# One dequantised block a unit, activations in the fifth unit, and prologue loads issued in steps

**Profile.** One profiled execution on the slowest core, in us unless ns is written; L12 is line 12 of the kernel. 1 busy time (PEld: TensorE's weight loads), 2 busy tenths in 40 slices (PEclk: granted clock), 3 DMA queues, 4 the chain that ended last, 5 costly groups with the idle time before them and its releaser, 6 DMA issues. The chain is left out here.

```text
span 598.4 us, 8440 instructions
## 1 busy us (share of the span) xinstructions
PE 549.1 (92%) x3113; PEld 476.3 (80%) x3113; DVE 357.4 (60%) x701; ACT 265.7 (44%) x712; POOL 138.5 (23%) x199
## 2 busy tenths in 40 slices
PE   7879889999969999989999449999999999999997
PEld 6769878988958888978879448787778887888885
DVE  4666598976678976699865249956744431311112
ACT  3645466763556763557644125766333321111110
POOL 1001445541445541455511413311000000000000
PEclk9989989999979999999999859999989999999999
DMA  9966966845757844746724911350443300300001
GB/s 233 266 238 261 346 229 233 291 160 184 253 212 228 292 135 180 255 167 230 246 89 175 346 59 36 111 170 1 156 126 108 95 15 0 141 0 1 0 1 70
DMA packets 38550, 94.87 MB, mean 159 GB/s; under 512 B 4392, under 2 KB 14650, under 8 KB 36078
## 3 DMA queue, kind: packets, MB, share of 16 engines
q1 hardware_dynamic: 32494, 53.83, 27.7%
q10 hardware_dynamic: 2160, 23.59, 11.3%
q0 software_dynamic: 3856, 16.91, 7.9%
HBM read 75.32 MB, written 19.07 MB: 158 GB/s over the span
## 5 line engine op out<-in xcount | busy, mean ns | idle before, releaser
L516 POOL TENSOR_SCALAR probs<-probs,rsums 128x256 f32<-128x256 f32 x128 | 62.5, 502 | 162.5 <-DVE rsums L892 162.5
L1136 PE MATMUL ps_ring<-pT,v_sb 128*96 128x512 f32 x192 | 53.6, 417 | 32.1 <-DVE pT L937 32.1
L1047 PE MATMUL ps_ring<-hT,wqT 128*128 128x256 f32 x576 | 79.1, 291 | 1.1 <-DVE wqT L745 1.1
L1047 PEld LDWEIGHTS ps_ring<-hT,wqT 128*128 128x128 f32 x576 | 74.4, 197 | 2.6 <-DVE wqT L745 1.3
L1149 PE MATMUL ps_ring<-woT,oT 128*128 128x512 f32 x288 | 72.9, 398 | 0.0
L1018 PE MATMUL ps_ring<-x2T,wgu 128*128 128x512 f32 (+1 forms) x288 | 68.0, 390 | 1.3 <-DVE wgu L838 1.3
L1136 PEld LDWEIGHTS ps_ring<-pT,v_sb 128*96 128x96 f32 x192 | 30.8, 169 | 45.6 <-issue 21.9
L1149 PEld LDWEIGHTS ps_ring<-woT,oT 128*128 128x128 f32 x288 | 54.8, 193 | 12.5 <-DVE qT L746 0.2
L1018 PEld LDWEIGHTS ps_ring<-x2T,wgu 128*128 128x128 f32 (+1 forms) x288 | 53.1, 186 | 13.2 <-issue 1.5
L635 ACT ACTIVATE oT<-ps_ring 32x128 fp32r<-32x128 f32 x96 | 25.6, 267 | 83.7 <-PE ps_ring L1136 83.0
L646 ACT ACTIVATE probs<-ps_scores,negmax 128x256 f32<-128x256 f32 x128 | 58.4, 468 | 8.2 <-DVE negmax L887 8.2
(11 more groups left out here) (115 smaller groups left out, 905.8 us busy)
## 6 DMA issues: line engine op xcount, KB each, us to landing
woT<-wo_scratch ACTq DMA_DIRECT2D x15, 1536.0 KB, 7.7
wo_scratch<-woT SPq DMA_DIRECT2D x4, 1536.0 KB, 6.4
wgu_scratch<-dq_q SPq DMA_DIRECT2D x16, 344.0 KB, 4.3
st_gu<-wgu_scratch SPq DMA_DIRECT2D x20, 256.0 KB, 4.4
wo_raw<-in_L_xattn_Wo_dram SPq DMA_DIRECT2D x1, 3072.0 KB, 16.3
dq_q<-_L_ffn_gate_qweight_dram SPq DMA_DIRECT2D x8, 344.0 KB, 4.3
dq_q<-in_L_ffn_up_qweight_dram SPq DMA_DIRECT2D x8, 344.0 KB, 4.1
dq_q<-_L_ffn_down_qweight_dram SPq DMA_DIRECT2D x10, 256.0 KB, 3.2
```

Of the source, the lines that this page charges most:

```text
L516: op = nc.gpsimd.tensor_scalar(probs[:, u % 2, h], probs[:, u % 2, h], rsums[:, u % 2, h:h + 1], 1.0, ALU.mult, ALU.mult)
L1047: op = nc.tensor.matmul(dst, stationary(a, c), moving(b, c), start=(c == 0 and n == 0), stop=(c == DC - 1 and n == len(PASSES) - 1))
L1136: op = nc.tensor.matmul(bank[0:HD], v_sb[:, pa, block_, kv * HD:(kv + 1) * HD], pT[:, pb, t], start=(t == 0 and n == 0), stop=(t == 1 and ...
```

**Starting point.**

| | before |
|---|---|
| time, median of 3 (lowest to highest) | 600.85 us (596.2 to 602.54) |
| the profiled execution, its span | 600.2 us, 598.4 us |
| TensorE busy | 549.1 us (92%) |
| VectorE, ScalarE, GpSimd busy | 357.4, 265.7, 138.5 us |
| mean granted TensorE clock | 0.969 |
| TensorE busy, clock, DMA GB/s in 30 to 40 us | 7.82 us, 0.83, 308 |
| the same in 40 to 50 us | 8.00 us, 0.83, 119 |
| the same in 335 to 375 us | 22.73 us of 40, 0.79, 117 |
| the same in 425 to 437 us | 9.91 us of 12, 0.94, 258 |
| the same in 437 to 598 us | 158.05 us of 161, 0.99, 45 |

**Computes.**

```python
# x, ctx: (8, 128, 512) f32; 16 heads, 4 key/value heads, 96 wide
x = x + tanh(g_xattn) * attention(layernorm(x), ctx, Wq, Wk, Wv, Wo)
    # hidden = concat(ctx, latents) on the sequence axis; q = latents @ Wq.T
    # k, v = hidden @ Wk.T, hidden @ Wv.T; softmax(q k / sqrt(96)) v @ Wo.T
x = x + tanh(g_ffn) * ffn(layernorm(x))
    # W[k, n] = scales[g_idx[k], n] * (w4[k, n] - (z4[g_idx[k], n] + 1))
    # h = silu(x @ Wg) * (x @ Wu); out = h @ Wd    (512 -> 1376 -> 512)
```

**Modification.** The lists of steps: in each pair the blocks D come one to a unit, none before the first P, and the eighth after the last O. In the last pair the three blocks stand in its first three units. In the prologue TensorE's transpose of the group indices (`z`) comes after two more transposes (`y`).

```diff
+TAIL_OF = (1, 2, 0)
 PRO_STEPS = """
     k0 H0 H1 H2 H3 k1 K0 k2 K1 q0 K2 q1 Q0.0 q2 Q0.1 v0 Q0.2 v1 v2 q3 q4 q5 z Q1.0
-    q6 q7 Z Q1.1 q8 q9 q10 q11 o6 o7 o8 o9 o10 o11 Q1.2 S8 E8 R8 o0 o1 o2 S9 o3 o4 o5 E9""".split()
+    q6 q7 y Q1.1 Z q8 q9 q10 q11 o6 o7 o8 o9 o10 o11 Q1.2 S8 E8 R8 o0 o1 o2 S9 o3 o4 o5 E9""".split()
 PAIR_STEPS = """
-    V0 V1 R1 V2 D0 V3 L
-    P0 Q2.0 S2 D1 O0 A E2 R2 Q2.1
-    P1 Q2.2 S3 D2 O1 E3 Y0 R3
...
-    P6 K0 K1 D7 K2 O6 P7 Y5 O7 S8 Y6 Q1.0 E8 Q1.1 Y7 R8 Q1.2 S9 E9""".split()
+    V0 V1 R1 V2 V3 L
+    P0 Q2.0 S2 D0 O0 A E2 R2 Q2.1
+    P1 Q2.2 S3 D1 O1 E3 Y0 R3
...
+    P6 K0 K1 D6 K2 O6 P7 Y5 O7 D7 S8 Y6 Q1.0 E8 Q1.1 Y7 R8 Q1.2 S9 E9""".split()
 LAST_STEPS = """
-    V0 V1 R1 D0 V2 D1 V3 D2
-    P0 Q2.0 S2 O0 E2 R2 Q2.1 N0
-    P1 Q2.2 S3 O1 E3 Y0 R3 N1 T0
-    P2 Q3.0 Q3.1 Q3.2 S4 O2 E4 Y1 R4 T1
+    V0 V1 R1 V2 V3
+    P0 Q2.0 S2 D0 O0 E2 R2 Q2.1 N0
+    P1 Q2.2 S3 D1 O1 E3 Y0 R3 N1 T0
+    P2 Q3.0 Q3.1 Q3.2 S4 D2 O2 E4 Y1 R4 T1
```

The prologue's loads on SyncE's queue; before, no wait stood between them:

```diff
+            load_wq(0)
+            sp.wait_ge(wk_in[QT - 1], 32)
+            sp.dma_start(wv_raw[:], Wv.rearrange("(j p) d -> p j d", p=P)).then_inc(wv_in, 16)
+            load_wq(1)
+            sp.wait_ge(wq_in[0], 32)
+            load_wq(2)
+            sp.wait_ge(wv_in, 16)
+            load_wq(3)
...
+            sp.wait_ge(wq_in[1], 32)
             sp.dma_start(wo_raw[:], Wo.rearrange("(b p) e -> p b e", p=P)).then_inc(wo_in, 16)
+            sp.wait_ge(wq_in[3], 32)
             sp.dma_start(xres[:], in_rows(x, 0)).then_inc(xres_in, 16)
```

The activations of the pair after next are loaded in the fifth unit, and the third down tile is loaded before the last residuals are stored:

```diff
-                elif i > 0:
-                    sp.wait_ge(ring_full, ring.first)
-                    load_next(i)
                 for g in range(FIRST_BLOCK[i], FIRST_BLOCK[i] + BLOCKS_IN[i]):
                     store_block(g)
                     if g + 2 < BLOCKS:
                         raw_block(g + 2)
+                    if i + 2 < PAIRS and g == FIRST_BLOCK[i] + 5:
+                        sp.wait_ge(ring_full, ring.done("H3"))
+                        load_next(i + 1)
...
                     load_gu(2)
                     load_gu(3)
+                    load_d(2)
```

The tails of the fourth head are put in another order (`TAIL_OF`), so that for one of three slices of the output weight a single 128-wide transpose covers the third head and the first tail behind it:

```diff
-                            at = (kv * GROUP + QT) * HD + j * TAIL - HD
+                            if j == QT - 1:
+                                at = (kv * GROUP + j) * HD
+                                op = nc.tensor.transpose(bank[:, b * P:(b + 1) * P], wo_raw[:, b, at:at + P], ident[:])
+                                continue
+                            at = (kv * GROUP + QT) * HD + TAIL_OF[j] * TAIL - HD
```

More of the change, by code:

```diff
@@ L70 @@
     k0 H0 H1 H2 H3 k1 K0 k2 K1 q0 K2 q1 Q0.0 q2 Q0.1 v0 Q0.2 v1 v2 q3 q4 q5 z Q1.0
-    q6 q7 Z Q1.1 q8 q9 q10 q11 o6 o7 o8 o9 o10 o11 Q1.2 S8 E8 R8 o0 o1 o2 S9 o3 o4 o5 E9""".split()
+    q6 q7 y Q1.1 Z q8 q9 q10 q11 o6 o7 o8 o9 o10 o11 Q1.2 S8 E8 R8 o0 o1 o2 S9 o3 o4 o5 E9""".split()
 PAIR_STEPS = """
-    V0 V1 R1 V2 D0 V3 L
-    P0 Q2.0 S2 D1 O0 A E2 R2 Q2.1
-    P1 Q2.2 S3 D2 O1 E3 Y0 R3
[L76 to L79, removed]
-    P6 K0 K1 D7 K2 O6 P7 Y5 O7 S8 Y6 Q1.0 E8 Q1.1 Y7 R8 Q1.2 S9 E9""".split()
+    V0 V1 R1 V2 V3 L
+    P0 Q2.0 S2 D0 O0 A E2 R2 Q2.1
+    P1 Q2.2 S3 D1 O1 E3 Y0 R3
+    P2 Q3.0 Q3.1 S4 D2 O2 E4 Y1 R4
+    P3 Q3.2 H0 S5 D3 O3 E5 Y2 R5
+    P4 H1 H2 S6 H3 D4 O4 E6 Y3 R6
+    P5 Q0.0 Q0.1 S7 D5 O5 E7 Y4 R7 Q0.2
+    P6 K0 K1 D6 K2 O6 P7 Y5 O7 D7 S8 Y6 Q1.0 E8 Q1.1 Y7 R8 Q1.2 S9 E9""".split()
 LAST_STEPS = """
-    V0 V1 R1 D0 V2 D1 V3 D2
-    P0 Q2.0 S2 O0 E2 R2 Q2.1 N0
-    P1 Q2.2 S3 O1 E3 Y0 R3 N1 T0
-    P2 Q3.0 Q3.1 Q3.2 S4 O2 E4 Y1 R4 T1
+    V0 V1 R1 V2 V3
+    P0 Q2.0 S2 D0 O0 E2 R2 Q2.1 N0
+    P1 Q2.2 S3 D1 O1 E3 Y0 R3 N1 T0
+    P2 Q3.0 Q3.1 Q3.2 S4 D2 O2 E4 Y1 R4 T1
     P3 X0 X1 S5 O3 E5 Y2 R5 X2 X3 W0
@@ L347, in _, with load_wq @@
             load_wk(2)
-            for kv in range(KV):
+            def load_wq(kv):
                 rows, dst = Wq[kv * GROUP * HD:(kv + 1) * GROUP * HD], wq_raw[:, kv * QT:(kv + 1) * QT]
@@ L351, in _ @@
                 sp.dma_start(dst[HD:P], rows[QT * HD:].rearrange("(j p) d -> p j d", p=TAIL)).then_inc(wq_in[kv], 16)
-                if kv == 0:
-                    sp.dma_start(wv_raw[:], Wv.rearrange("(j p) d -> p j d", p=P)).then_inc(wv_in, 16)
+            load_wq(0)
[6 more added lines that the diff above has]
+            load_wq(3)
             sp.dma_start(gates[:, 0:1], bass.AP(g_xattn.tensor, 0, [[0, P], [1, 1]])).then_inc(small_in, 16)
@@ L474, in _ @@
             for n in range(GU_EARLY, NT):
-                load_d(n)
+                if n > GU_EARLY:
+                    load_d(n)
                 if n + W_EARLY < NT:
@@ L634, in evacuate @@
                         for j in range(QT):
-                            nc.scalar.activation(oT[HD:P, b, HIGH, j], o[TAIL * j:TAIL * (j + 1), GROUP - 1], ACT.Copy)
+                            nc.scalar.activation(oT[HD:P, b, HIGH, j], o[TAIL * TAIL_OF[j]:TAIL * (TAIL_OF[j] + 1), GROUP - 1], ACT.Copy)
                         nc.scalar.activation(oT[0:HD, b, HIGH], o[:, 0:QT], ACT.Copy).then_inc(ring_high, 1)
@@ L900, in attention_out @@
                     for j in range(QT):
-                        nc.vector.tensor_tensor(lo[HD:P, j], o[TAIL * j:TAIL * (j + 1), GROUP - 1], hi[HD:P, j], ALU.subtract)
+                        nc.vector.tensor_tensor(lo[HD:P, j], o[TAIL * TAIL_OF[j]:TAIL * (TAIL_OF[j] + 1), GROUP - 1], hi[HD:P, j], ALU.subtract)
                     nc.vector.tensor_tensor(lo[0:HD], o[:, 0:QT], hi[0:HD], ALU.subtract).then_inc(ring_free, 1)
@@ L1153, in follow @@
                 for step in steps:
-                    if step == "z":
+                    if step == "y":
                         pe.wait_ge(gi_rows, 1)
```

**Forecast.** The prediction took TensorE to bound the kernel almost everywhere. Gains of 16.1 + 1.2 + 3.1 + 3.6 = 24 us, 4.5 given back and 2.5 for the prologue: 601 - 24 + 4.5 - 2.5 = 579 us, range 572 to 587.

**Outcome.** New time over old: 0.947, so faster.

The changed kernel takes 567.84 us (median of 4 executions, 565.09 to 572.98) against 600.72 us before (median of 4): a ratio of 0.947, with a 95% interval of 0.940 to 0.954. The profiled execution spans 565.6 us where the one before spanned 598.4.

A forecast was written before the change was run, and what follows sets the result against it.

The forecast's parts named there:

- the largest term: Start of the last pair: TensorE's 16.14 us idle before the first attention product leaves the path.
- The step that failed: the earlier pairs: Three earlier pairs: one block leaves the stretch ahead of the first attention product, about 1.2 us each, 3.6 in all.
- The last pair: Three blocks one to a unit, behind the probabilities: 16.1 us of hole and 1.2 of half clock gained.
- given back: Last pair: blocks share VectorE with its units, at most 3.6 us; residuals have less time to arrive, perhaps 1.
- The third down tile: Fetched before the last residual is stored: a 2.09 us hole and about 1 us of slow clock go, 3.1.
- The prologue: Stepping the prologue's loads counted as 2 to 3 us gained, mostly by the transposes it drops.
- The forecast way to end slower: Held prologue loads leave DMA engines unfilled, output weights some 15 us late, store's wait moves to first units: 606 us; slower 0.03.

**Why the prediction was too high.**

The forecast was 579 us, with 572 to 587 as its range; 567.84 us were measured. The direction and the largest term were right, one term was three times too small.

**The main cause of the gain is that VectorE, which serves its list in order, no longer stands at a weight block whose data (packed weights, or table rows gathered by index) is still on its way while TensorE needs the probabilities that VectorE splits.** In the last pair that is 14.4 us: with the three blocks alone put ahead again TensorE idled 18.93 us there and the kernel took 586.03 us, 18 more. In the three earlier pairs it is 11.0 us, in full only with the earlier load of the activations beside it: with the blocks alone put back the kernel took 579.19 us, 11 more; with the load alone put back, 574.27 us, 6 more.

- **The step that failed: the earlier pairs.** It said that one block leaves the stretch ahead of the first attention product (probabilities times V), and priced that at 1.2 us of VectorE's work a pair, 3.6 in all, with the first pair's 2.09 us hole as the only row. (The 1.2 is itself of a 512-wide block; those of the first two pairs are 688 wide and take 0.57 and 0.88 us.) They gained 11.0. The block's work was the wrong price: what went away was the waits for its data, and half-clock time behind them, for which the sum had nothing. Before, TensorE idled 2.09 and 1.90 us ahead of the first two attention products of the first pair, 4.75 ahead of the second of the second pair and 2.80 ahead of the second of the third; only the first of these was read. VectorE's waits for gathered rows in these pairs before (total, times, longest):

```profile
DVE dq_q L809 <- DMA dq_t<-table_gu,idx: 6.5, 3, 3.5
...
DVE dq_q L809 <- DMA dq_t<-table_d,idx: 1.8, 1, 1.8
```

  After, there is none. What is left are 6.5 us of waits for raw data, later in the first two pairs, with no hole of TensorE behind them. The longest of the missed holes in the trace of the kernel before, all engines, second pair:

```profile
167.40 0.88 DVE L809 SCALAR_TENSOR_TENSOR dq_q<-dq_q,dq_t 128x688 f32<-128x688 int32 x1 [3.50 <-DMA dq_t<-table_gu,idx]
...
171.63 1.27 DVE L937 TENSOR_TENSOR pT<-ps_pt,pT 128x512 fp32r<-128x512 f32 x2
...
172.46 1.14 PE L1136 MATMUL ps_ring<-pT,v_sb 128*96 128x512 f32 x2 [4.75 <-DVE pT L937]
```

  VectorE waited 3.50 us for gathered rows, then worked off what had queued behind them, and the split of the probabilities came 4.75 us late for TensorE. Of the 11.0 us, idle time ahead of attention products makes 7.7 (the holes of the three pairs, 4.83, 5.58 and 3.46 us before, 2.24, 2.24 and 1.73 after); the other 3.3 are TensorE's busy time, which fell by 1.7 and 1.6 us in the first two pairs. Their mean granted clock was 0.98 and 0.96 before and 1.00 after: products behind their holes ran at half clock (six in 2.85 us in place of 1.60).
- **The load of the activations was not priced at all.** The sum has no term for it. With the blocks moved and the load left at the pair's start, the kernel took 6.4 us more than with both moved; VectorE waited 2.52 us for the activations in the second pair, and TensorE idled as long. A second hole of 3.57 us in that run, behind a late block, is not shown to come from the load.
- **The last pair: 12.7 us forecast (16.1 and 1.2, less 3.6 and 1 given back), 14.4 measured.** The mechanism was right, though it named only the store and the raw read of the chain: VectorE also waited 10.84 us for the second block's gathered rows there, while the store ran, and then 6.43 for the third's raw data. Less was given back than feared: the holes of 2.10 and 1.50 us before two later attention products are the visible part. That the chain is made of the blocks' own gather, store and read, and made longer by traffic, was shown with the three blocks put ahead again: with 2.5 MB of other reads also moved behind the blocks the hole shrank from 18.93 to 10.68 us, not to the 6 expected.
- **The third down tile: 3.1 forecast, 4.0 measured.** Its hole of 2.09 us is gone, and the half clock behind it cost more than the 1 us allowed: from the first of the tile's twelve products to the next gate tile it took 4.4 us before (435.13 to 439.57) and 2.8 after (403.98 to 406.80). The earlier fetch was not put back alone, but with the last pair's blocks put ahead again the hole stayed away, so that it does not hang on them.
- **The prologue: 2 to 3 forecast, mostly by dropped transposes; 3.4 measured, of which 1.3 by those.** With the old order of the tails the first V product started at 58.00 us in place of 56.69. The stepped loads gave nothing: without them it started at 55.17. The rest, some 2 us, lies ahead of the transposes of the output weight, which start at 40.5 us where they started at 42.6, with or without the other two edits of the prologue. That leaves the later transpose of the group indices, before which TensorE had idled 1.86 us; it was not tried alone.
- **The forecast way to end slower did not come.** It needed the output weights some 15 us late; their transposes start 2.1 us earlier than before.

**What to carry to other kernels.**

On an engine that serves several chains in one fixed order, put the step whose data may still be on its way behind the steps that another engine is waiting for, and price such a step by its waits in every repetition of the loop, not by its work in one. When a step ahead of a wait is taken away, look at what the next step in the list waits for: here the move of the blocks paid in full only together with an earlier load, and with the one or the other put back the kernel took 11 and 6 us more.

**What the runs showed of the hardware.**

A transfer's time depends on what else is in flight. On SyncE's own queue, a block's store of 256 KB took 12.12 us in the last pair before, right behind 2.5 MB of reads, and 6.82 with the blocks at the same place and these reads behind them. Across issuers, a gather that GpSimd started was ready some 11 us after its issue beside a 1.5 MB read that ScalarE started 0.9 us later; the median of the 16 gathers of its kind in that run is 6.8 us. The Trainium skill says in "DMA: Bandwidth & Descriptors", section "Issuing engines are not separate DMA queues", that transfers which different engines start run on the same 16 DMA engines and interleave. The gather's delay agrees with that; on which of the 16 engines its parts ran is not shown.

A queue's issuer can also be the delay: with the last pair's blocks ahead again SyncE took 10.33 us to issue four 256 KB reads, and a store that was ready stood behind them for 7.5 us.

The length of one hole did not tell whether the clock would fall behind it. In the changed kernel six attention products behind a hole of 1.50 us took 2.85 us, at half clock; in the kernel before six behind a hole of 2.80 us took 1.60, at full clock:

```profile
349.15 2.85 PE L1151 MATMUL ps_ring<-pT,v_sb 128*96 128x512 f32 x6 [1.50 <-DVE pT L948]
```

```profile
259.89 1.60 PE L1136 MATMUL ps_ring<-pT,v_sb 128*96 128x512 f32 x6 [2.80 <-DVE pT L937]
```
